# Row vectors spread over partitions by DMA through DRAM instead of by matmuls, in a transformer layer

### What does this kernel compute?

```python
x = rmsnorm(layernorm(tokens), norm_w)
q, k, v = split(x @ Wq), split(k_of(x @ Wkv)), split(v_of(x @ Wkv))
q = q / max(norm(q), 1e-12) * (q_gamma + 1) * 8        # the same for k
sim = tanh(q @ k.T / 50) * 50 / 8
out = softmax(sim) @ v
x1 = tokens + merge_heads(out) @ Wo
y = x1 + gelu(layernorm(x1) @ binarized(w1).T + b1) @ binarized(w2).T + b2
```

### What was edited?

The row vectors go to a small DRAM tensor, and DMAs read each row back 64 times, into the 64 partitions of its head. The jobs nq, nk and ob and the splits into three parts are gone; a slot has six places. One VectorE instruction multiplies q and k of a pair by their norms, one divides the outputs of two pairs. Both gammas are folded into q's copy by ScalarE, the inverse root takes seven refining steps after its guess instead of nine, and the normed x is written over x.

```diff
-PLACES = 9
-SCORES_AFTER, VALUES_AT = 2, 5
+PLACES = 6
+SCORES_AFTER, VALUES_AT, DENOMINATORS_BEFORE = 0, 3, 5
 SLOTS = [
...
+    [(PREP, "x", 0), (PREP, "qk", 0), (PREP, "qk", 1), (FIN, "pv", 7), (PREP, "v", 0), (PREP, "v", 1)],
+    [(PREP, "qk", 2), (PREP, "qk", 3), (PREP, "qk", 12), (NORM, "pv", 0), (PREP, "v", 2), (PREP, "ss", 0)],
+    [(PREP, "qk", 13), (PREP, "qk", 14), (PREP, "qk", 15), (NORM, "pv", 1), (PREP, "v", 3), (PREP, "ss", 3)],
+    [(PREP, "qk", 4), (PREP, "qk", 5), (FIN, "wo", 0), (NORM, "pv", 2), (PREP, "v", 4), None],
+    [(FIN, "ta", 0), (PREP, "qk", 6), (PREP, "qk", 7), (NORM, "pv", 3), (PREP, "qk", 8), (PREP, "qk", 9)],
+    [(PREP, "ss", 1), (PREP, "qk", 10), (PREP, "qk", 11), (NORM, "pv", 4), (PREP, "ss", 2), (FIN, "t2", 0)],
+    [(PREP, "v", 5), (FIN, "h", 0), (FIN, "h", 1), (NORM, "pv", 5), (FIN, "h", 2), (FIN, "h", 3)],
+    [(PREP, "v", 6), (PREP, "v", 7), None, (NORM, "pv", 6), (FIN, "y", 0), (FIN, "ty", 0)],
 ]
+                    if i % 2:
+                        copy = nc.scalar.activation(target, bank, ACT.Copy)
+                    else:
+                        copy = nc.scalar.activation(target, bank, ACT.Copy, scale=gq[:, i // 2:i // 2 + 1])
+            def norms_to_dram(r, parity):
+                sp.wait_ge(rnorm_steps, r * NEWTON_STEPS + NEWTON_STEPS)
+                sp.dma_start(norm_rows[parity], rnorm[:, :]).then_inc(norms_out, 16)
+            def load_norms(g, j, parity):
+                r = norm_round(g, j)
...
+                    sp.wait_ge(units_ready, g * PAIRS + (j if j == PAIRS - 1 else j - 1))
+                for e in range(2):
+                    row = norm_row(2 * j, e)
+                    rows = norm_rows[0 if isinstance(r, int) and r == 0 else parity, row:row + 33:32, :]
+                    sp.dma_start(norms[j % 2][e * DH:(e + 1) * DH, :, :], rows.partition_broadcast(DH))\
+                        .then_inc(norms_loaded[j % 2], 16)
+            def dens_to_dram(n, parity):
+                sp.wait_ge(rden_ready, n + 1)
+                for e in range(2):
+                    for s in range(2):
+                        c = 32 * (2 * e + s)
+                        sp.dma_start(den_rows[parity, e, :, s, :], rden[c:c + PAIRS, :]).then_inc(dens_out, 16)
+            def load_dens(n, parity, k):
...
+                for e in range(2):
+                    rows = den_rows[parity, e, 2 * k:2 * k + 2, :, :]
+                    sp.dma_start(dens[k % 2][e * DH:(e + 1) * DH, :, :, :], rows.partition_broadcast(DH))\
+                        .then_inc(dens_loaded[k % 2], 16)
                 for j in range(PAIRS):
-                    takes(j, range(0, 3))
+                    takes(j, [0])
                     tanh(j, 0)
+                    takes(j, [1])
                     tanh(j, 1)
-                    takes(j, range(3, 5))
+                    takes(j, [2])
                     exp(j, 0)
                     takes(j, [VALUES_AT])
                     exp(j, 1)
-                    takes(j, range(6, 9))
+                    takes(j, [4, 5])
-                elif kind in ("nq", "nk"):
-                    pe.wait_ge(rnorm_parts, 5 if early(group, i) else group * 5 + 10)
-                    parts = rn3[1] if early(group, i) else rn3[parity]
-                    mm = nc.tensor.matmul(bank, spread[:, 0, 2 * i + (kind == "nk"), :], parts[:, :], start=True,
-                                          stop=True)
-                elif kind == "ob":
-                    pe.wait_ge(rden_parts, group * 6 + 6)
-                    for s in range(2):
-                        mm = nc.tensor.matmul(bank[:, s * SEQ:(s + 1) * SEQ], spread[:, 1, 2 * i + s, :], rd3[:, :],
-                                              start=True, stop=True)
+            def unit_vectors(g, j, parity):
+                dve.wait_ge(norms_loaded[j % 2], g * (PAIRS // 2 * 32) + (j // 2 + 1) * 32)
...
+                nc.vector.tensor_tensor(units[j % 2][:, :, :], raw[:, t:t + 2, :], norms[j % 2][:, :, :], ALU.mult)\
+                    .then_inc(units_ready, 1)
+            def divide(n, parity, k):
+                dve.wait_ge(dens_loaded[k % 2], n * 64 + (k // 2 + 1) * 32)
...
+                nc.vector.tensor_tensor(o, o, dens[k % 2][:, :, :, :], ALU.mult).then_inc(o_divided, 1)
```

More of the change, by code:

```diff
@@ L69 @@
[L69 to L75, removed]
-}
-LN1_POWER_AT, LN2_POWER_AT, GELU_AFTER = 3, 5, 6
-PART_STEPS = (range(0, 2), range(2, 5))
+    (0, 5): ["den_reciprocal"],
+    (1, 5): ["divide0"],
+    (2, 1): ["divide1", "stats"],
+    (2, 4): ["divide2"],
+    (2, 5): ["divide3"],
+    (3, 5): ["apply"],
+    (5, 1): ["ln2_apply"],
+    (5, 5): ["newton0"],
@@ L80 @@
+    (6, 0): ["newton1", "newton2"],
+    (6, 1): ["newton3"],
+    (6, 2): ["newton4", "newton5"],
+    (6, 4): ["newton6"],
+}
+UNITS_AT = (0, 0, 0, 0, 0, 0, 0, 5)
+LN1_POWER_AT, LN2_POWER_AT, GELU_AFTER = 3, 4, 6
 BY_SCALAR = ("qk", "v", "pv")
@@ L132 @@
 EARLY_PAIRS = 4
-def early(group, j):
-    return isinstance(group, int) and group == 0 and j < EARLY_PAIRS
 class Job:
@@ L156, in job_of @@
     return Job((AT_1 if prep else AT_1_ENDING).jobs[kind, i], g - 1)
[L159 to L171, removed]
 def last_job(kind, i):
@@ L180, in rank, with norm_round, norm_row, build @@
     return (QK_FIRST if isinstance(group, int) and group == 0 else QK_ORDER).index(t)
-O_TURNS = 3
+O_TURNS = 2
 def o_place(j, parity):
     return j if j >= O_TURNS else j + PAIRS * parity
+RAW_SINGLE = 12
 def raw_place(t, parity):
-    return t if t < 12 else t + 4 * parity
-def build(nc, x, wq, wkv, wo, w1, w2, vectors, sel32, sel16, out):
+    return t if t < RAW_SINGLE else t + 4 * parity
+def norm_round(group, pair):
+    return 0 if isinstance(group, int) and group == 0 and pair < EARLY_PAIRS else group + 1
+def norm_row(t, e):
+    return 32 * (t % 4) + 2 * (t // 4) + e
+def build(nc, x, wq, wkv, wo, w1, w2, vectors, sel32, out):
     f32, f16, bf16, i32 = mybir.dt.float32, mybir.dt.float16, mybir.dt.bfloat16, mybir.dt.int32
@@ L243, in build @@
         newton = sb("newton", [P, TOK])
-        part_n = sb("part_n", [P, TOK], bf16)
-        rn3 = [sb(f"rn3_{b}", [P, TOK], bf16) for b in range(2)]
+        norms = [sb(f"norms{b}", [P, 2, TOK]) for b in range(2)]
         v_sb = [sb(f"v_sb{b}", [P, NTT, INNER]) for b in range(2)]
-        k_unit = [sb(f"k_unit{b}", [P, TOK]) for b in range(2)]
-        q_unit = [sb(f"q_unit{b}", [P, TOK]) for b in range(2)]
+        units = [sb(f"units{b}", [P, 2, TOK]) for b in range(2)]
         probs = [[sb(f"probs{b}{s}", [P, 2 * KT * SEQ]) for s in range(2)] for b in range(2)]
@@ L253, in build @@
         o_sb = sb("o_sb", [P, PAIRS + O_TURNS, TOK])
-        rden = newton[:, 0:SEQ]
-        part_d = part_n[:, 0:SEQ]
-        rd3 = sb("rd3", [P, SEQ], bf16)
+        rden = sb("rden", [P, SEQ])
+        dens = [sb(f"dens{b}", [P, 2, KT, SEQ]) for b in range(2)]
         residual = sb("residual", [P, NTT, DIM])
@@ L271, in build @@
         den_ps = ctx.enter_context(nc.psum_tensor("den_ps", [P, 2 * SEQ], f32))
+        norm_rows = nc.dram_tensor("norm_rows", (2, P, TOK), f32, kind="Internal").ap()
+        den_rows = nc.dram_tensor("den_rows", (2, 2, PAIRS, 2, SEQ), f32, kind="Internal").ap()
         consts_loaded = sem("consts_loaded")
@@ L296, in build @@
         rnorm_steps = sem("rnorm_steps")
-        rnorm_parts = sem("rnorm_parts")
+        norms_out = sem("norms_out")
+        norms_loaded = [sem(f"norms_loaded{b}") for b in range(2)]
+        units_ready = sem("units_ready")
         scores_full = sem("scores_full")
@@ L303, in build @@
         den_done = sem("den_done")
-        rden_parts = sem("rden_parts")
+        rden_ready = sem("rden_ready")
+        dens_out = sem("dens_out")
+        dens_loaded = [sem(f"dens_loaded{b}") for b in range(2)]
+        o_divided = sem("o_divided")
         row_stats2 = sem("row_stats2")
@@ L368, in iteration @@
                 if group_follows(g, 2):
-                    sp.wait_ge(x_normed, g * NTT + 2 * NTT)
+                    taken(sp, job_of(g, "x", 0, prep, fin))
                     load_x(g + 2)
+                load_norms(g, 2, 1 - b)
+                load_norms(g, 3, 1 - b)
+                if isinstance(g, int) and g == 0:
+                    norms_to_dram(1, 1)
+                if fin:
+                    dens_to_dram(g - 1, 1 - b)
+                    load_dens(g - 1, 1 - b, 0)
+                    load_dens(g - 1, 1 - b, 1)
+                load_norms(g, 4, 1 - b)
+                if fin:
+                    load_dens(g - 1, 1 - b, 2)
+                    load_dens(g - 1, 1 - b, 3)
+                for j in range(5, PAIRS):
+                    load_norms(g, j, 1 - b)
+                if prep:
+                    norms_to_dram(g + 2, b)
+                    load_norms(g + 1, 0, b)
+                    load_norms(g + 1, 1, b)
                 if fin:
@@ L381, in last @@
             def last():
+                dens_to_dram(GROUPS - 1, 1)
```

(118 more changed lines are left out.)

122 lines of the change are left out of this document (43 added, 79 removed).

### What did one profiled run look like?

How to read it: one execution, slowest core, us unless ns; L and a number is a source line. 1 busy time by engine, 2 the same in 40 slices (tenths; PEclk the granted TensorE clock), 3 DMA queues, 4 the chain that set the end, 5 groups by cost and what they waited for, 6 DMA issues and landing times.

```text
span 1406.0 us, 23813 instructions
## 1 busy us (share of the span) xinstructions
PE 1264.7 (90%) x8072; PEld 612.9 (44%) x8072; DVE 759.4 (54%) x1264; ACT 958.4 (68%) x1331; POOL 407.3 (29%) x551
## 2 busy tenths in 40 slices
PE   5899999799998999989899898998999999998965
PEld 1444444444444444444444444444444444444432
DVE  6655563655545465554655547464465655537443
ACT  6788586576865678566785767777676785866540
POOL 0333223232231323223242232322322232222320
PEclk9999999999999999999999999999999999999997
DMA  3000000000000000000000000000000000000000
GB/s 127 16 8 1 1 24 1 24 2 0 24 1 25 1 1 23 1 25 1 1 23 1 24 1 19 6 1 25 0 24 1 1 24 1 16 1 16 1 15 8
DMA packets 28039, 18.17 MB, mean 13 GB/s; under 512 B 1040, under 2 KB 27152, under 8 KB 27792
## 3 DMA queue, kind: packets, MB, share of 16 engines
q1 hardware_dynamic: 26960, 14.68, 3.6%
q10 hardware_dynamic: 960, 1.85, 0.4%
HBM read 12.33 MB, written 4.19 MB: 12 GB/s over the span
## 4 chain that ended last, share of the span: by engine, by line
PE 60%; ACT 15%; DVE 11%; issue 11%; POOL 1%; ACTq 0%; DVEq 0%; DMA 0%; POOLq 0%
PE score L653 14%; PE work L605 11%; PE work L560 8%; PE work L579 7%; PE work L634 4%; ACT squares L478 4%; PE work L590 4%; PE work L597 3%; PE work L584 3%; ACT o_sb L493 3%; ACT raw L496 3%; DVE residual L876 2%; PE den_ps L666 2%; ACT probs L526 2%; ACT probs L521 2%
## 5 line engine op out<-in xcount | busy, mean ns | idle before, releaser
L431 POOL TENSOR_TENSOR key_sums<-probs 128x512 f32<-128x512 f32 x256 | 325.9, 1274 | 909.1 <-ACT probs L526 906.4
L521 ACT ACTIVATE probs<-score 128x1024 f32<-128x1024 f32 x256 | 251.5, 1046 | 139.6 <-PE score L653 139.4
L526 ACT ACTIVATE probs<-probs 128x1024 f32<-128x1024 f32 x256 | 274.6, 1073 | 0.2
L653 PE MATMUL score<-q_unit,k_unit 64*128 64x256 f32 x2048 | 264.2, 399 | 4.4 <-DVE k_unit L841 2.3
L605 PE MATMUL work<-probs,v_sb 128*64 128x256 f32 x2048 | 249.3, 385 | 16.6 <-DVE hid L853 16.0
L478 ACT ACTIVATE squares<-work 128x512 f32<-128x512 f32 x256 | 157.6, 616 | 152.0 <-PE work L579 151.7
L653 PEld LDWEIGHTS score<-q_unit,k_unit 64*128 64x128 f32 x2048 | 194.1, 192 | 69.9 <-issue 50.5
L605 PEld LDWEIGHTS work<-probs,v_sb 128*64 128x64 f32 x2048 | 135.8, 136 | 127.5 <-issue 41.9
L841 DVE SCALAR_TENSOR_TENSOR q_unit<-work,small,raw 128x512 f32<-128x512 f32 x128 | 96.0, 750 | 168.7 <-PE work L597 168.7
L496 ACT ACTIVATE raw<-work 128x512 f32<-128x512 f32 x256 | 159.4, 623 | 0.0
L845 DVE TENSOR_TENSOR o_sb<-o_sb,work 128x512 f32<-128x512 f32 x128 | 83.9, 685 | 82.4 <-PE work L612 82.4
(11 more groups left out here) (97 smaller groups left out, 1297.9 us busy)
## 6 DMA issues: line engine op xcount, KB each, us to landing
x_in<-in_tokens_dram SPq DMA_DIRECT2D x16, 256.0 KB, 3.2
residual<-in_tokens_dram SPq DMA_DIRECT2D x16, 256.0 KB, 2.8
out_dram<-out_sb SPq DMA_DIRECT2D x16, 256.0 KB, 2.3
probs<-in_Wkv_dram SPq DMA_DIRECT2D x2, 512.0 KB, 6.7
spread<-in_sel_dram ACTq DMA_DIRECT2D x1, 1024.0 KB, 11.5
probs<-in_Wq_dram ACTq DMA_DIRECT2D x1, 512.0 KB, 4.6
wo_sb<-in_Wo_dram SPq DMA_DIRECT2D x1, 512.0 KB, 11.7
consts<-in_sel_dram SPq DMA_DIRECT2D x1, 257.0 KB, 4.1
```

What stands on the lines that cost most here:

```text
L431: nc.gpsimd.tensor_tensor(key_sums[b][:, s, :, :], tiles[:, :, 0, :], tiles[:, :, 1, :], ALU.add)\
L521: nc.scalar.activation(probs[j % 2][s][:, :], score[:, s, :], ACT.Tanh, scale=1.0 / SOFTCLAMP).then_inc(scores_taken, 1)
L526: nc.scalar.activation(probs[j % 2][s][:, :], probs[j % 2][s][:, :], ACT.Exp, scale=SOFTCLAMP * DH ** -0.5).then_inc(probs_ready, 1)
L653: mm = nc.tensor.matmul(score[:, s, c:c + SEQ], keys, q_unit[j % 2][own, s * SEQ:(s + 1) * SEQ], start=True, stop=True)
```

### How long did it take before?

| | before |
|---|---|
| time of the profiled execution | 1407.84 us |
| its span | 1406.0 us, 23813 instructions |
| TensorE busy (PE) | 1264.7 us, 90% |
| VectorE (DVE) | 759.4 us, 54% |
| ScalarE (ACT) | 958.4 us, 68% |
| GpSimd (POOL) | 407.3 us, 29% |
| DMA moved | 18.17 MB |
| chain that ended last, by engine | PE 60%, ACT 15%, DVE 11%, issue 11% |

### What happened to the run time?

Change in run time: -4.0%.

The kernel after took 1351.03 us, the median of four runs (1348.91 to 1354.26), against 1408.97 us before: a ratio of 0.9596, 95% interval 0.9579 to 0.9614. It is 58 us faster where 90 were forecast, and 3 us above the upper end of the range.

What follows compares the result with a forecast made beforehand. The prediction took TensorE, busy 90% of the span, to bound the kernel. It summed 84 + 35 - 25 - 4 = 90 us saved, giving 1319 us, and predicted 1316 us, range 1285 to 1348.

Steps and rivals of the forecast that it cites:

- the cadence of 0.22 us for 512 columns: On TensorE, 384 products go: 256 at 0.22 us are 56 us, 256 half-width ones at 0.11 are 28, 84 us saved.
- 35 us of TensorE's old waits: With the removed products go TensorE's waits for a free bank and the edges between jobs, estimated at 35 us.
- 25 in slots with three or four q/k tiles: In these slots ScalarE has more work than TensorE, which waits there: 1.5 us a group, 25 us in all.
- only how much work it has: VectorE gets less work: splits into three parts go, unit vectors and divisions come in half as many instructions.
- the bare round trips: The two round trips through DRAM stand uncovered at the kernel's start and end, costing some 4 us.
- The prediction's way to a slower kernel: 24 broadcasts a group land serially at 3.2 us; with row writes up to 93 us a group, about 1490 us; slower 0.06.
- hidden there, as forecast: The new transfers, 96 MB in all, take about 330 us of sixteen engines at the queue's present rate, and hide.

### Why the prediction had the direction right and the size wrong

**What made it faster.** TensorE's work list is shorter: 384 spread products went, and its busy time fell from 1264.7 to 1184.3 us, by 80.4 where the cadence of 0.22 us for 512 columns gave 84. It is the main cause. With as many columns put back as dummy products (the first product of each q, k and v job made twice, 384 in all) the kernel took 1419.35 us against 1351.03, and its twelve middle groups took 1017.3 us, to a microsecond what they take in the kernel before. In those groups the DMA, the unit vectors in one instruction and the new table bring about nothing taken together; part of the agreement is luck, since a wait ahead of the x job for which the trace names no releaser was 12.3 us longer with the dummy products than in the kernel before. In the trace of the kernel before, products of 512 columns, each with its own weights, start 0.22 us apart (nine in a row, from 709.04 to 710.77 us, at a granted clock of 1.00). The Trainium skill ("TensorE: Matmul & The Clock Gate", section "Back-to-back issue gap") gives N/2.4 + 2.5 ns, by which an estimate for 512 columns is 216 ns, as the gap of an isolated product, and about 131 ns for a stream of weight loads and products; the trace has the first figure in a stream, and the second was not seen.

**The step that failed.** The sum let 35 us of TensorE's old waits go and 29 us of new ones come: 25 in slots with three or four q/k tiles, where ScalarE has more work than TensorE, and 4 at the start and the end. TensorE was to be idle 6 us less. It was idle 21 us more, 162.6 us against 141.3: 5.1 of it in the twelve middle groups and 16.2 at the start and the end. Both terms were too small, the new waits by more. About 72 us of old waits went: 22.2 of the 30.2 us for the normalised rows of the second layer norm, 16.0 of a pv job (probabilities times v) for hid, the feed-forward's hidden rows that VectorE writes and the GELU reads, 26.1 for ScalarE to empty the bank of the attention's output, and 7.9 for the three bfloat16 parts of the rows. About 97 us came: 34.4 of a pv job for ScalarE's copy of a v tile, 16.3 of the products for hid (the h products) for VectorE, 22.3 of the scores for unit vectors, 17.9 of the output projection for divided outputs, and 6.4 of the last transposes for VectorE.

None of the new waits is the one that was forecast: in the twelve groups TensorE waited 0.2 us for ScalarE's squares of q/k tiles and not at all for its copies of them. The 34.4 and 16.3 us lie in the seventh and eighth slot and come from the order of VectorE, an engine busy 48% of the time. There the four instructions that write hid alternate with six refining steps of the inverse norms behind a unit vector of 1.2 us; the GELU starts 3.39 us late in a group, and behind it, in ScalarE's order, the copy of the v tile that empties the pv job's bank. With five of those steps put behind the last hid instruction, the same work took 1315.76 us, 35 less than the kernel after; with the steps cut to 16 of 512 columns, which leaves most norms unrefined, 1292.73. The prediction had asked of VectorE only how much work it has, which did fall, from 759.4 to 641.9 us, and not what stands ahead of what. The steps stood between the hid instructions in the kernel before too, and there the GELU did not wait, because ScalarE came to it 3.2 us after the last hid. It is the new table, with two h products in the last places of a shorter slot, that made the order matter; this is read from the two traces, and no run moves the h products alone.

That the new order gives back 35 us and the forecast missed by 35 (1316 against 1351) is chance. The miss is made up, in round numbers, of 4 us of stream (84 against 80.4), 15 of waits in the middle, 12 at the start and the end, and 3 by which the forecast of 1316 stood below its own sum of 1319. The new order takes TensorE's idle time in the middle groups from 82.0 to 57.6 us, below the 76.9 of the kernel before, and shortens the end by 1 us only.

**A first explanation that fell.** The first put the pv job's wait down to the place of the v tile alone. With the v tiles moved to other places the kernel took 1347.2 us, 4 less: 20.0 of the 34.4 us went to the next job, which needed the last hid. Of the changes tried, only those to VectorE's steps remove the wait.

**The price of the stream holds only if the banks let it.** With the spread products cut to a quarter in the kernel before, and nothing else, the time fell by 27 us, not by the 63 of the cadence: TensorE was busy 46.2 us less in the middle groups and idle 23.8 more, waiting for ScalarE to empty a bank. In the kernel after, the jobs left the table as well, and the twelve groups gained 58.1 us for 63.2 us less of work. That the free banks make this difference is argued, not shown by a run.

**Start and end.** "Some 4 us" for the bare round trips was too little: TensorE was idle 5.5 us longer at the start and 10.7 at the end. At the start it waits once for 6.0 us for a unit vector whose norms VectorE had awaited for 7.2 us, while the row went out and came back. At the end TensorE waits 10.7 us for the first division, where it waited 4.0 us before for the last of the three bfloat16 parts; in this wait VectorE stands 7.5 us for the row to go out and come back. The granted clock fell in the end too, from 0.95 to 0.89; what that cost was not measured.

**The slower side.** The prediction's way to a slower kernel had the 24 loads of a group land one after another at 3.2 us each. They take longer, 4.3 to 4.8 us, but overlap: one after another they would fill 111 us of a group's 80. Cut to 16 columns of 512 or 256 they gave back 11 us, 1.0 of it in the twelve middle groups: they are hidden there, as forecast, though the queue was busy 34.2% of the span (461 us of sixteen engines) and not the 380 or so that the old rate gave with the old transfers added.

### What carries over to other kernels?

Price what leaves the bounding engine by its cadence, then ask of every engine in order, also one that is half idle, which instruction the next stage waits for and what stands ahead of it: here the place of a few steps of about 0.7 us ahead of the GELU's input cost 35 us beside a gain of 58. A table that is made shorter can turn an order that did no harm into one that does. When a wait is removed and the time stays, read the next job's releaser; the cause is further up. The broadcast through DRAM cost little here while other groups' work covered it (1.0 of 960 us for its bytes), and stood bare at the start and the end, where VectorE waited 7.2 and 7.5 us for a row.

### What did the runs show of the hardware?

- GpSimd's additions went from 1274 to 1404 ns on average, and stayed slow, at 1453, when the queue moved 23.9 MB in place of 120.4. Their shortest and median are unchanged (1259 and 1272 ns), the longest grew from 1718 to 2341 ns, and the unit vectors, which read two tiles of SBUF, vary from 1160 to 2293 ns: some instances are held up, not all slowed. The Trainium skill ("SBUF — State Buffer", section "Who interferes with whom") says that a VectorE instruction with two SBUF inputs contends with a GpSimd one that reads SBUF, and that DMA never contends with a compute engine. The runs agree with the second in so far as fewer bytes made nothing in the middle faster (1.0 us of 960); the first fits these durations, but no run here takes the two apart.
- At the end the granted clock fell from 0.95 to 0.89 on average, with TensorE busy 151 of 198 us instead of 159 of 195; the middle stayed at 0.98. The kernel with VectorE's steps in the other order shows a mean of 0.963 over its span, the kernel after 0.962, so the 35 us between them are not the clock's.
